# Layer 0 of a decoder: the transform read from a copy in SBUF and added a batch later, the moments of x made a batch earlier

### Which function is being tuned?

```python
x = x + _L0_attn_ref(_layernorm(x, axis=-1), ...)
x = x + _L0_xattn_ref(_layernorm(x, axis=-1), ctx_1024, ...)
...
def _L0_attn_ref(x, Wqkv, conv_w, conv_b, null_k, null_v, W_out, b_out):
    qkv = x @ Wqkv
    q, k, v = jnp.split(qkv, 3, axis=-1)
    k = _compress(k, conv_w, conv_b)      # 4 positions to 1
    v = _compress(v, conv_w, conv_b)
    ...
    attn = jax.nn.softmax(dots, axis=-1)
    out = jnp.einsum('bhij,bhjd->bhid', attn, v)
    out = out @ W_out + b_out
    out = jnp.fft.fft(jnp.fft.fft(out.astype(jnp.float32), axis=-1), axis=-2).real
    return out
```

### Which lines change?

ScalarE copies the finished transform from KV to a new tile `tr` in SBUF, and TensorE waits for that copy before it writes KV again. VectorE adds batch b-2's transform from `tr` after the fold of b-1, in place of adding that of b-1 between the maxima; ScalarE's copy of z waits for its corrections. Moments, root and shift are made three batches ahead in place of two, those of batch 2 ahead of the loop, and the normalisation of b+2 stands before the exponentials of round 1.

```diff
+        tr = sb("tr", [P, S])
# sync
+            load_x(XIN_RING)
             load_weight(1)
             for b in range(B):
-                if b + XIN_RING < B:
-                    load_x(b + XIN_RING)
+                if b + XIN_RING + 1 < B:
+                    load_x(b + XIN_RING + 1)
# gpsimd
             end_keys(0)
+            root(2, 0, aggr, eps_done, rstd_done)
...
                 mask(b, 1)
-                if b + 2 < B:
-                    root(b + 2, 0, aggr, eps_done, rstd_done)
+                if b + 3 < B:
+                    root(b + 3, 0, aggr, eps_done, rstd_done)
                 if b:
                     add_bias(b - 1)
# scalar
             def copy_z(b):
                 act.wait_ge(z_done.sem, z_done.at(b, 1))
+                if b:
+                    act.wait_ge(ext_done.sem, ext_done.at(b - 1, 2))
                 act.activation(z[:, :], TA[:, :], ACT.Copy).then_inc(zs_done.sem, 1)
...
+            def copy_transform(b):
+                act.wait_ge(fft_done.sem, fft_done.at(b, 1))
+                act.activation(tr[:, :], KV[:, :], ACT.Copy).then_inc(tr_copied.sem, 1)
...
                 exponentials(b, 0)
+                if b + 2 < B:
+                    normalise(b + 2)
                 exponentials(b, 1)
                 if b + 1 < B:
                     queries(b + 1)
                     keys(b + 1)
-                if b + 2 < B:
-                    normalise(b + 2)
                 exponentials(b, 2)
...
                     copy_weight(b - (B - 2))
+                if b:
+                    copy_transform(b - 1)
                 cross(b, 1)
...
             copy_z(B - 1)
+            copy_transform(B - 1)
# tensor, at keys_values(b + 1), transform(b - 1) of the last turn and transform(B - 1)
-                        pe.wait_ge(fft_step.sem, fft_step.at(b - 2, 8))
+                        pe.wait_ge(tr_copied.sem, tr_copied.at(b - 2, 1))
# vector
             def add_transform(b):
-                a, s = KV[:, 0:2 * NCOS]..., KV[:, 2 * NCOS:]...
+                a, s = tr[:, 0:2 * NCOS]..., tr[:, 2 * NCOS:]...
                 dve.wait_ge(bias_added.sem, bias_added.at(b, 2))
-                dve.wait_ge(fft_done.sem, fft_done.at(b, 1))
+                dve.wait_ge(tr_copied.sem, tr_copied.at(b, 1))
...
             minus_maxima(0)
+            moments(2, 0, bn, aggr)
+            shifts(2)
             for b in range(B):
...
                     fold(b - 1)
+                if b >= 2:
+                    add_transform(b - 2)
                 if more:
                     keys_values(b + 1)
-                if b + 2 < B:
-                    moments(b + 2, 0, bn, aggr)
+                if b + 3 < B:
+                    moments(b + 3, 0, bn, aggr)
                 turn_n(b, 0)
-                if b + 2 < B:
-                    shifts(b + 2)
                 if b >= 2:
                     next_moments(b - 2)
                 turn_n(b, 1)
                 divide(b, 0)
                 turn_o(b, 0)
+                if b + 3 < B:
+                    shifts(b + 3)
...
                     maxima(b + 1, 0, (3,))
-                if b:
-                    add_transform(b - 1)
                 if more:
                     maxima(b + 1, 1, (0, 1, 2))
...
             fold(B - 1)
+            add_transform(B - 2)
             next_moments(B - 2)
             next_peak(B - 2)
             add_transform(B - 1)
```

More of the change, by code:

```diff
@@ L317, in layer0_mixing @@
         z_done, zs_done = sem("z_done", 2), sem("zs_done", 2)
-        fft_done, fft_step = sem("fft_done"), sem("fft_step", 8)
+        fft_done, tr_copied, fft_step = sem("fft_done"), sem("tr_copied"), sem("fft_step", 8)
         xa_done, cross_in, bias_added = sem("xa_done", 2), sem("cross_in", 2), sem("bias_added", 2)
@@ L843, in _ @@
             project_z(B - 1)
-            pe.wait_ge(fft_step.sem, fft_step.at(B - 2, 8))
+            pe.wait_ge(tr_copied.sem, tr_copied.at(B - 2, 1))
             transform(B - 1)
@@ L956, in add_transform @@
                 pairs = xr.rearrange("p (u v) d -> p u v d", u=2)
-                a, s = KV[:, 0:2 * NCOS].rearrange("p (v d) -> p v d", v=2), KV[:, 2 * NCOS:].rearrange("p (v d) -> p v d", v=2)
+                a, s = tr[:, 0:2 * NCOS].rearrange("p (v d) -> p v d", v=2), tr[:, 2 * NCOS:].rearrange("p (v d) -> p v d", v=2)
                 dve.wait_ge(bias_added.sem, bias_added.at(b, 2))
-                dve.wait_ge(fft_done.sem, fft_done.at(b, 1))
+                dve.wait_ge(tr_copied.sem, tr_copied.at(b, 1))
                 for u in range(2):
```

### What did one profiled run look like?

One profiled execution on the slowest core, in us unless ns is written; L12 is line 12 of the kernel. 1 busy time (PEld: TensorE's weight loads), 2 busy tenths in 40 slices (PEclk: granted clock), 3 DMA queues, 4 the chain that ended last, 5 costly groups with the idle time before them and its releaser, 6 DMA issues. The chain is left out here.

```text
span 750.1 us, 9292 instructions; the slowest of 8 cores (745.6 to 750.1 us)
## 1 busy us (share of the span) xinstructions
PE 568.5 (76%) x3351; PEld 293.8 (39%) x3356; DVE 485.4 (65%) x990; ACT 247.3 (33%) x414; POOL 253.1 (34%) x265
## 2 busy tenths in 40 slices
PE   4596988897788889898754477757647999574596
PEld 4334443544345354545233233224311323343364
DVE  2504667878668767776877588878664571553673
ACT  0202525243151515233430387751301344211020
POOL 0300416153170715243451477834100262301241
PEclk9786999899799989899785598878855999879698
DMA  6600202003020201001000471000394000000000
GB/s 207 180 34 2 67 1 85 2 1 123 0 85 1 85 1 43 16 1 57 0 1 0 102 250 32 1 0 1 76 137 40 1 1 1 1 0 0 1 0 29
DMA packets 19781, 31.28 MB, mean 42 GB/s; under 512 B 4293, under 2 KB 12942, under 8 KB 19606
## 3 DMA queue, kind: packets, MB, share of 16 engines
q1 hardware_dynamic: 19734, 30.68, 15.5%
HBM read 28.00 MB, written 2.90 MB: 41 GB/s over the span
## 5 line engine op out<-in xcount | busy, mean ns | idle before, releaser
L443 POOL TENSOR_SCALAR_AFFINE_SELECT pt<-pt 128x1024 f32<-128x1024 f32 x64 | 69.4, 1106 | 202.5 <-ACT pt L526 202.3
L526 ACT ACTIVATE pt<-psum 128x1024 f32<-128x1024 f32 x64 | 61.9, 1018 | 67.4 <-PE psum L673 67.4
L609 PE MATMUL psum<-wckv,xt 128*128 128x512 f32 x128 | 75.4, 732 | 0.8 <-ACT xt L498 0.8
L883 DVE TENSOR_REDUCE top<-psum 128x8 f32<-128x264 f32 (+1 forms) x64 | 50.2, 823 | 33.4 <-PE psum L646 33.3
L1826 POOL TENSOR_SCALAR_AFFINE_SELECT d_pt<-d_pt 128x128 f32<-128x128 f32 (+1 forms) x48 | 23.1, 487 | 88.3 <-ACT d_pt L1899 88.2
L671 PE MATMUL psum<-qt,kpad 32*128 32x512 f32 x256 | 40.8, 710 | 13.0 <-ACT pt L526 13.0
L609 PEld LDWEIGHTS psum<-wckv,xt 128*128 128x128 f32 x128 | 38.3, 316 | 26.3 <-issue 18.5
L641 PE MATMUL psum<-kpad,qt 32*128 32x258 f32 (+3 forms) x512 | 31.6, 362 | 21.3 <-DVE top L883 16.1
L2145 DVE TENSOR_REDUCE d_top<-psum 128x1 f32<-128x384 f32 (+3 forms) x44 | 27.4, 641 | 27.5 <-PE psum L1962 26.9
L1349 POOL TENSOR_TENSOR h<-up,gate 128x512 f32<-128x512 f32 x32 | 41.1, 1303 | 10.4 <-ACT up L1479 5.4
L1999 PE MATMUL psum<-d_pt,d_v 128*32 128x512 f32 (+3 forms) x128 | 43.5, 449 | 0.9 <-ACT d_nd L1856 0.5
(11 more groups left out here) (345 smaller groups left out, 1174.6 us busy)
## 6 DMA issues: line engine op xcount, KB each, us to landing
xin<-in_x SPq DMA_DIRECT2D x8, 512.0 KB, 6.2
ctx_t<-in_ctx_t SPq DMA_DIRECT2D x8, 512.0 KB, 4.7
xres<-in_x_mirrored SPq DMA_DIRECT2D x8, 512.0 KB, 3.9
parts_dram<-d_part SPq DMA_DIRECT2D x2, 768.0 KB, 7.5
d_qs<-parts_dram SPq DMA_DIRECT2D x12, 128.0 KB, 6.6
d_ks<-parts_dram SPq DMA_DIRECT2D x12, 128.0 KB, 7.2
rot<-in_rot SPq DMA_DIRECT2D x1, 1024.0 KB, 12.3
raw_weight<-in_l0f_down SPq DMA_DIRECT2D x1, 704.0 KB, 6.1
```

The source lines that it names most:

```text
L443: pool.affine_select(out=p, in_=p, pattern=[[0, 2], [1, S]], compare_op=ALU.is_ge, fill=0.0, base=1, channel_multiplier=-CF).then_inc(mask ...
L526: act.activation(pt[:, n % 2, 2 * i:2 * i + 2, :], quad[:, 2 * i:2 * i + 2, :], ACT.Exp, scale=D ** -0.5)\
L609: last = pe.matmul(KV[:, :], xt[:, k, i:i + CF * (NC - 1) + 1:CF], wckv[:, i, k, :], start=i == 0 and k == 0, stop=i == CF - 1 and k == KT ...
L883: last = dve.tensor_reduce(top[:, t, :, 2 * f:2 * f + 2], quad[:, :, OFF[t]:OFF[t] + 2 * nk].rearrange("p r (e k) -> p r e k", e=2), AX.X, ...
```

### How long did it take before?

| | |
|---|---|
| median of 3 runs | 750.64 us (750.3 to 751.53) |
| the profiled execution | 751.84 us; span of its slowest core 750.1 us |
| spans of the 8 cores | 745.6 to 750.1 us, granted clock 0.848 to 0.859 |
| busy share TensorE, VectorE, ScalarE, GpSimd | 76%, 65%, 33%, 34% |
| 60 to 330 us (batch loop) | TensorE busy 236.10 of 270.00 us, VectorE 195.82, ScalarE 96.65, GpSimd 90.56; granted clock 0.91 |
| granted clock 205.00 to 217.90 / 217.90 to 222.00 / 235.00 to 238.00 | 1.00 / 0.61 / 0.65 |
| ScalarE before the exponentials of round 1 (L526 at 207.01) | idle 3.09 us, ended by TensorE |
| ScalarE's normalisation (L491 at 213.96) | 2.07 us, then the exponentials of round 2 at 215.94 |
| ScalarE before the second half of the cross attention (L539 at 232.99) | idle 5.86 us |
| VectorE before the bias of keys (L873 at 205.68) | idle 4.67 us, ended by TensorE |
| TensorE's L641 that waits for the maxima, in two neighbouring batches | starts at 235.14 and 276.52 us: 41.4 us a batch |

### What happened to the run time?

Change in run time: -2.5%.

| | before | after |
|---|---|---|
| the profiled execution | 751.84 us | 731.22 us |
| the undisturbed runs | 750.3 to 751.53 us | 731.22 to 733.31 us |
| ratio, 95% interval | | 0.9751 (0.973 to 0.9771) |
| span of the slowest core, profiled execution | 750.1 us | 729.5 us |
| busy share TensorE, VectorE, ScalarE, GpSimd | 76%, 65%, 33%, 34% | 77%, 67%, 35%, 35% |

The kernel became 2.5% faster: 0.9751 of the 750.76 us that the kernel before took beside it is 732.1 us, 18.7 us less. The median of all runs after, 736.99 us, holds two executions (763.19 and 740.67 us) in which the slowest core of one die ended 33 and 10 us behind that of the other die at a lower clock; the ratio leaves them out.

A forecast was written before the change was run, and what follows sets the result against it. TensorE was taken as the bound, nearly without pause except two stalls per batch. About 28 us gained over the batches, less some 2 us ahead of the loop and 3 at the end, net 23: 727.5 us, range 717 to 738.

The forecast's parts named there:

- TensorE stalls twice in a batch: Batch loop: TensorE waits 1.91 us for round 2's exponentials and 2.19 us for the maxima, both ending on moved work.
- each stall costs clock as well: TensorE's products behind each wait run at granted clock 0.61 to 0.65, costing 1.3 to 1.7 us a stall.
- 5 us a batch for five steady batches: Batch loop: 5 us gained in each of five batches, out of about 7 us that both stalls are worth.
- GpSimd's two additions to the residual in front of the mask of round 2: GpSimd's queue in the batch loop: they precede that mask, so values of round 2 wait about 1 us.
- small waits of some 0.5 us behind the maxima: Batch loop: waits of this size were to show there, so that not all of the stalls' worth comes.
- moments and shift ahead of the loop: Before the batch loop: making these there was to cost some 2 us, set against the gain.
- the additions of batch 6, now behind the last fold: End of the kernel: these additions, standing later than before, were to cost 3 us.
- the first and seventh: Batches counted apart from the steady ones, with a gain of 2 to 3 us.
- The strongest way to the other side: Additions from SBUF beside GpSimd's masks delay the keys' bias; TensorE gains a 3 us stall: 755 us; chance of slower 0.05.

### Why was the prediction right, and where it was off?

- The prediction said that TensorE stalls twice in a batch, 1.91 us for the exponentials and 2.19 us for the maxima, and that both waits end on work that the change moves. That was right, and the loss of these two waits and of the slow clock behind them is the main cause of the measured 18.7 us. With only the transform's additions moved the kernel was 1.03% faster, with only the moments moved 1.53%, with both 2.49%; with the first only, TensorE still waited 3.74 us for the exponentials, with the second only, still 2.19 us for the maxima. The two halves alone do not simply add up: with only the additions moved, six of eight cores lost 5 to 6 us in the last batch that the whole change does not lose.
- It said that each stall costs clock as well, 1.3 to 1.7 us. That was right for most stalls. From the start of batch 0 to the end of the loop TensorE's busy time for the same 2035 instructions fell from 279.78 to 273.27 us. Behind the old wait of 1.91 us in batch 3 eight products with the values took 1.94 us; where only a 1.59 us wait is left they take 1.07. In batch 2 of the kernel before, though, the wait of 1.93 us for the exponentials cost no clock: the products behind it took 1.06 us.
- The whole was mis-sized, 23 us forecast and 18.7 measured. The term that was off is "5 us a batch for five steady batches". Batches 1, 3 and 5 gave 4.2, 5.1 and 6.4 us, but 2 and 4 gave -0.8 and 0.4: 15.4 in place of 25. The prediction counted GpSimd's two additions to the residual in front of the mask of round 2, with about 1 us of wait; the wait was 1.6 us in batches 1 and 3 and 3.2 in 2 and 4. What it missed is GpSimd's root in front of those additions: the root needs the moments, and the moments now stand behind the additions of the transform, so GpSimd idled 1.58 us in batches 2 and 4 and everything behind it came late. With the root moved behind the mask and nothing else changed, batch 4 took 34.9 us in place of 40.9, batch 2 39.85 in place of 44.76, and the kernel 726.7 us, ratio 0.9637.
- Batch 2 was not a steady batch, though it was counted as one. VectorE rounds a weight at its end, and TensorE waits there for a transpose: 4.14 us in the kernel before, 5.60 in the changed kernel, and 5.60 with the root moved behind the mask. So time gained ahead of that wait went in part into the wait.
- The prediction expected small waits of some 0.5 us behind the maxima. They came: in six of the seven later batches of the changed kernel TensorE waits 0.61 or 0.62 us for a transpose ahead of the product with `pick_last`.
- It put moments and shift ahead of the loop at a cost of 2 us. That was too much. The loop starts at 74.80 us in place of 74.89, and the first batch took 0.6 us longer on the profiled core but 0.7 to 0.9 us less on the other seven.
- It put the additions of batch 6, now behind the last fold, at a cost of 3 us. That was wrong in sign. The last stretch fell from 56.36 to 54.15 us. Those additions had stood ahead of the last transposes and the fold, for which TensorE waited 9.84 us and now waits 6.13; behind the fold they run while TensorE makes the last transform. With only the moments moved the 9.84 us stayed, with only the additions moved it was 6.13.
- The errors partly cancel, so by luck the total lay nearer than its parts: 9.6 us too much for the five steady batches and 1.2 for the first and seventh (3 forecast, 1.8 measured), 2.1 and 5.2 us too little ahead of the loop and at its end. Together that is 3.5 us, the 23 forecast against 19.5 from the start of the program to the end of the loop.
- The strongest way to the other side was that the additions, now from SBUF, are slowed beside GpSimd's work, 755 us. The mechanism exists, but it struck elsewhere. In a batch of the loop two of the ten operations were slowed (1.01 to 1.13 us in place of 0.28 to 0.42), and TensorE did not wait for the turned keys in the changed kernel. With VectorE's moments put ahead of the transform's additions, four additions took 7.4 us in place of 1.6 in the last batch of the slowest core, and TensorE waited 8.54 us. That the changed kernel escaped this was not foreseen: all eight of its profiled cores entered the last batch at the low clock, late enough for VectorE's eight additions to be done before GpSimd's two began.

### What carries over to other kernels?

When a piece of work moves to an idle stretch of its engine, check what stands behind it in that engine's queue and who waits for that: here the transform's additions fitted into VectorE's wait, but pushed the moments behind them past the moment when GpSimd wanted them, and GpSimd's queue passed the delay on to a mask two entries later. Price a TensorE stall with the slow clock behind it: in batch 3 of the kernel before, a wait of 1.91 us cost some 3.5, an estimate from its wait and what the operations behind it took beyond their times at full clock. And read the gain batch by batch: a total that is 80% of the forecast was here three batches in full and two with nothing.

### What did the runs show of the hardware?

In these traces a VectorE operation with two operands in SBUF is held up by a running GpSimd operation, and an addition that reads one operand from PSUM is not. The kernel before shows both within a microsecond, in its last batch; VectorE, and then GpSimd:

```profile
387.44 0.41 DVE L970 TENSOR_TENSOR x<-x,psum 128x254 f32<-128x254 f32 x1
387.89 2.03 DVE L973 SCALAR_TENSOR_TENSOR x<-z_mid,x 1x129 f32<-1x129 f32 x1
```

```profile
387.43 2.34 POOL L433 TENSOR_TENSOR own_x<-own_x,xres 128x1024 f32<-128x1024 f32 x1 [6.68 <-ACT own_x L539]
```

The addition from PSUM took its 0.41 us beside GpSimd's addition, the correction from SBUF 2.03 in place of 0.28: it ended at 389.92, GpSimd's addition at 389.77. The Trainium skill, "SBUF — State Buffer", section "Who interferes with whom", states that a VectorE instruction with two SBUF inputs contends with a GpSimd instruction that reads SBUF, and one with at most one such input does not outside certain modes. By that rule copying the transform from PSUM to `tr` makes its additions subject to GpSimd, which they were not before, and the traces agree: 0.41 us each from PSUM, up to 2.59 from `tr`.

The second surprise is how sharply cores of one run part in the last batch. In three of the experiments (only the transform's additions moved; GpSimd's root behind the mask; the moments ahead of the additions) twelve of the 24 profiled cores needed 53.5 to 54.2 us from the last product with `pick_last` to the first product behind the loop, and twelve 59.2 to 60.1 us, though none of these changes alters the program of the last batch against that of the changed kernel. What parts them is there before any addition: in the late twelve the first eight scores of the batch took 1.14 us, the full clock; in the other twelve they took 1.48 to 2.09. TensorE with the moments ahead of the additions, a late core and then one that was not:

```profile
340.04 1.14 PE L684 MATMUL psum<-qt,kpad 32*128 32x512 f32 x8
```

```profile
333.56 2.09 PE L684 MATMUL psum<-qt,kpad 32*128 32x512 f32 x8
```

At the full clock the masks come early, and GpSimd's two additions start 8.4 us into the batch, at 348.30 us, just ahead of VectorE's at 348.73. At the low clock they start 11.9 us into it, at 345.20 us, when VectorE's eight additions (340.52 to 343.27) are done. So the faster start made the slower batch. All eight profiled cores of the changed kernel started at 2.09 us and took 54.1 to 54.2 us. No run changed the clock alone, so that it sets which way a core goes is read from the traces and not tested.
